# Zero fill in 14 parts, a load-only SyncE, ScalarE evicting and storing, shared experts and gathers moved

**Trace summary.** How to read it: one execution, slowest core, us unless ns; L and a number is a source line. 1 busy time by engine, 2 the same in 40 slices (tenths; PEclk the granted TensorE clock), 3 DMA queues, 4 the chain that set the end, 5 groups by cost and what they waited for, 6 DMA issues and landing times. The chain is left out here.

```text
span 1367.0 us, 21810 instructions
## 1 busy us (share of the span) xinstructions
PE 865.8 (63%) x6782; PEld 465.9 (34%) x6782; DVE 862.5 (63%) x2612; ACT 532.2 (39%) x899; POOL 539.6 (39%) x569
## 2 busy tenths in 40 slices
PE   5186999999999535666666203989953466566500
PEld 3021222222223323555555101435442455555400
DVE  7068999999985574454556445767647355455522
ACT  2053778878777212333233100553511233222200
POOL 4014255521102487720543571101268770154175
PEclk8565999999999857677656565788776778766655
DMA  7991012242000434766777251220071575677611
GB/s 196 309 281 54 20 48 67 67 103 69 4 1 2 181 137 97 176 156 145 157 161 150 70 144 33 73 72 26 2 287 44 130 199 143 134 167 159 151 54 54
DMA packets 266204, 154.49 MB, mean 113 GB/s; under 512 B 151920, under 2 KB 251888, under 8 KB 265328
## 3 DMA queue, kind: packets, MB, share of 16 engines
q1 hardware_dynamic: 221720, 103.72, 30.8%
q0 software_dynamic: 12288, 25.19, 6.8%
q10 hardware_dynamic: 32088, 24.19, 6.2%
HBM read 50.73 MB, written 72.55 MB: 90 GB/s over the span
## 5 line engine op out<-in xcount | busy, mean ns | idle before, releaser
L489 DVE TENSOR_REDUCE Aatt_mx<-Aatt_sc 128x1 f32<-128x512 f32 x439 | 273.1, 683 | 8.0 <-PE Aatt_sc L300 7.5
L423 ACT ACTIVATE Aatt_prob<-Aatt_st 128x1024 f32<-128x1024 f32 x256 | 247.7, 1022 | 67.3 <-PE Aatt_st L313 66.3
L300 PE MATMUL Aatt_sc<-ks,qs 48*128 48x512 bf16 x496 | 155.0, 411 | 28.2 <-DVE Aatt_mx L489 11.8
L325 PE MATMUL Aatt_pv<-Aatt_prob,vg 128*32 128x512 f32 x1024 | 139.0, 615 | 0.6 <-ACT Aatt_prob L423 0.6
L1960 PE MATMUL M1ex_gu<-M1ex_first,M1ex_rows_in 128*128 x224 | 65.0, 291 | 85.0 <-DMA M1ex_rows_in<-slots_in 82.0
L1960 PE MATMUL M2ex_gu<-M2ex_first,M2ex_rows_in 128*128 x224 | 61.0, 274 | 85.5 <-DMA M2ex_rows_in<-slots_in 82.6
L313 PE MATMUL Aatt_st<-qs,ks 51*128 51x512 bf16 x512 | 105.7, 389 | 4.0 <-ACT Aatt_prob L423 2.6
L300 PEld LDWEIGHTS Aatt_sc<-ks,qs 48*128 48x128 bf16 x496 | 36.1, 94 | 201.7 <-DVE Aatt_mx L489 167.3
L827 DVE CUSTOM_DVE_ANT_0 Batt_sc<-Batt_sc,mask 128x160 f32<-128x160 f32 (+1 forms) x256 | 75.3, 347 | 34.1 <-PE Batt_sc L655 32.8
L2095 DVE SCALAR_TENSOR_TENSOR M1ex_hid<-M1ex_gu,unscale,M1ex_sil 128x256 f32<-128x256 f32 x56 | 27.1, 483 | 110.6 <-ACT M1ex_sil L2045 110.2
L2095 DVE SCALAR_TENSOR_TENSOR M2ex_hid<-M2ex_gu,unscale,M2ex_sil 128x256 f32<-128x256 f32 x56 | 27.1, 483 | 109.0 <-ACT M2ex_sil L2045 108.9
(11 more groups left out here) (551 smaller groups left out, 2266.3 us busy)
## 6 DMA issues: line engine op xcount, KB each, us to landing
slots_out<-vn SPq DMA_DIRECT2D x112, 256.0 KB, 2.6
slots_in<-zero ACTq DMA_DIRECT2D x2, 7168.0 KB, 57.6
u<-second SPq DMA_DIRECT2D x4, 2048.0 KB, 16.6
first<-split_cut SPq DMA_DIRECT2D x6, 704.0 KB, 6.5
M1ex_first<-first SPq DMA_DIRECT2D x1, 4096.0 KB, 13.6
M2ex_first<-first SPq DMA_DIRECT2D x1, 4096.0 KB, 13.3
qs<-stack SPq DMA_DIRECT2D x32, 96.0 KB
ks<-stack SPq DMA_DIRECT2D x30, 96.0 KB
```

The source lines that it names most:

```text
L300: mm = pe.matmul(sc_bank(n, i), queries, ks[k][rows, jp, h * CH:(h + 1) * CH], start=True, stop=kind != "excess")
L325: mm = pe.matmul(pv[32 * j:32 * j + 32, :], vg[k][:, kc, j, :], prob[(2 * s + j % PAIR) % 4][:, j // PAIR, :], start=kc == 0, stop=kc == T ...
L423: act.activation(prob[e % 4][:, :, :].rearrange("p a c -> p (a c)"), st[pr][:, :, :].rearrange("p a c -> p (a c)"), ACT.Exp, scale=SCALE). ...
L489: ins = dve.tensor_reduce(mx[k][:, m, h:h + 1], scores, AX.X, ALU.max)
```

**Timings so far.**

| what | value |
|---|---|
| median of 3 runs (lowest to highest) | 1371.31 us (1360.02 to 1374.13) |
| the profiled execution: its time, its span | 1368.78 us, 1367.0 us |
| busy share: PE, DVE, ACT, POOL | 63%, 63%, 39%, 39% |
| mean granted TensorE clock | 0.748 |

**Computes.**

```python
x = x + attn_a(layernorm(x))      # 16 heads of width 8, full softmax over 1024 keys
x = x + moe(layernorm(x))
x = x + attn_b(layernorm(x))      # same heads, causal band of 32 keys
x = x + moe(layernorm(x))

def moe(x):                       # T = 2048 rows, 64 experts of inner width 64, top 6 of 4 out of 8 groups
    shared = silu(x @ sg_w.T) * (x @ su_w.T) @ sd_w.T          # inner width 128
    scores = sigmoid(x @ gate_w.T) + gate_bias
    group_mask = top 4 groups by their maximum
    topk_w, topk_i = top_k(scores * group_mask, 6);  topk_w /= topk_w.sum() + 1e-8
    h = silu(einsum('th,eih->eti', x, eg_w)) * einsum('th,eih->eti', x, eu_w)
    return shared + einsum('te,eti,ehi->th', comb, h, ed_w)    # comb: topk_w at topk_i
```

**Modification.** The zero fill of `slots_in` is no longer two DMAs at the start of full attention, but 14 of a seventh of that size each, two in every pair of full attention but the first. In the expert phases SyncE only loads quads, the ring of loaded quads grows from 3 to 5 and that of results from 3 to 4. The copy of the result out of PSUM goes from VectorE to ScalarE, and the store's issue from SyncE's to ScalarE's queue. The shared experts' chunks are interleaved with the norm and routing of the second batch ahead of the quads. In the first expert layer the gathers and additions of the last 4 of 16 tiles move into the start of banded attention, ahead of the norm of the second batch there. `send` buffers and `xhl` become common to both layers for this (left out below).

```diff
--- before.py
+++ after.py
@@ -395,9 +395,13 @@
         @block.scalar
         def _(act):
             act.sem_inc(exp_done, FREE)
-            for rows in env.slots_in:
-                act.dma_start(rows.rearrange("(p a) c -> p a c", p=P),
-                              env.zero[:, :].rearrange("p (a c) -> p a c", a=1).to_broadcast([P, BLOCKS, 2 * C])).then_inc(env.zeroed, 16)
+
+            def zero_rows(part):
+                b, i = part // (ZERO_PARTS // B), part % (ZERO_PARTS // B)
+                many = B * BLOCKS // ZERO_PARTS
+                act.dma_start(env.slots_in[b][i * many * P:(i + 1) * many * P, :].rearrange("(p a) c -> p a c", p=P),
+                              env.zero[:, :].rearrange("p (a c) -> p a c", a=1).to_broadcast([P, many, 2 * C])
+                              ).then_inc(env.zeroed, 16)
 
...
@@ -455,6 +459,8 @@
                     act.wait_ge(pv_done, ONE + n * STEPS + s)
                     if s == TB:
                         sums_out(n, 0)
+                    if n and s in (3, 11):
+                        zero_rows(2 * (n - 1) + (s > TB))
                     for off, kk, blk in score_blocks(s, k, nxt, nxt2):
                         above(n + off, blk)
                     for pr in range(2):
...
+        late = range(TB + EARLY, 2 * TB)
+        rows_back = {j: sb(f"rows_back{j}", [P, SLOTS, C], F32) for j in late}
+        gathered = {j: sem(f"gathered{j}") for j in late}
+        combine_step, combined = sem("combine_step"), sem("combined")
...
 
             copy_v(0, 0)
+            for j in late[:3]:
+                gather_tile(pool, env, j, rows_back[j], gathered[j])
             cut_max(0, 0)
+            for j in late[3:]:
+                gather_tile(pool, env, j, rows_back[j], gathered[j])
 
...
@@ -635,10 +649,10 @@
                     pool.wait_ge(pv_done, ONE + n * STEPS)
                     pool.sem_inc(env.pool_passed, 1)
                     copy_v(n + 1, (k + 1) % 3)
+                if nxt:
+                    cut_max(n + 1, (k + 1) % 3)
                 if n == 0:
                     rest_of(norm_of_batch_gpsimd(pool, env, n2))
-                if nxt:
-                    cut_max(n + 1, (k + 1) % 3)
...
 
             def second_batch():
+                for _ in late:
+                    yield
+                    yield
                 yield from norm_of_batch_tensor(pe, env, n2, bank)
                 yield from qkv_tensor(pe, env, n2, v2, bank)
...
 
             def second_batch():
+                for i, j in enumerate(late):
+                    dve.wait_ge(gathered[j], 16 * SLOTS)
+                    combine_tile(dve, env, j, rows_back[j], combine_step, (SLOTS - 1) * i, combined)
+                    yield
+                    yield
+                dve.wait_ge(combined, len(late))
                 yield from norm_of_batch_vector(dve, env, n2, 1)
                 yield from qkv_vector(dve, env, v2, bank, 1)
...
+ZERO_PARTS = 2 * (NG - 1)
...
 def scatter_rows(pool, env, send, b):
 
 
-    pool.wait_ge(env.zeroed, 16 * B)
+    pool.wait_ge(env.zeroed, 16 * ZERO_PARTS)
...
 
 
-X_RING, OUT_RING, BACK_RING = 3, 3, 3
+X_RING, OUT_RING, BACK_RING = 5, 4, 3
+EARLY = 4
 GROUP = 4
 ALL_SENT = 16 * TB * SLOTS
+
+
+SHARED_FROM = OUT_SLOTS + NORM_SLOTS + 6
+
+
+def beside_shared(before, shared):
+
+
+    def chunks(b):
+        for c in range(2 * b, 2 * b + 2):
+            yield from shared(c)
+
+    first, second = chunks(0), chunks(1)
+    for slot in range(OUT_SLOTS + NORM_SLOTS + ROUTE_SLOTS + 4):
+        next(before, None)
+        next(first, None)
+        if slot >= SHARED_FROM:
+            next(second, None)
+    for part in (before, first, second):
+        rest_of(part)
+
+
+def gather_tile(pool, env, j, rows, done):
+
+
+    for k in range(SLOTS):
+        pool.indirect_dma_start(rows[:, k, :], None, env.slots_out[j // TB], bass.IndirectOffsetOnAxis(
+            ap=env.sends[j // TB].index[:, j % TB, k:k + 1].bitcast(U32), axis=0)).then_inc(done, 16)
+
+
+def combine_tile(dve, env, j, rows, step, before, done):
+
+
+    for k in range(SLOTS):
+        if k:
+            dve.wait_ge(step, before + k)
+        dve.scalar_tensor_tensor(env.x[:, j, :], rows[:, k, :], env.sends[j // TB].weight[:, j % TB, k:k + 1],
+                                 env.x[:, j, :], ALU.mult, ALU.add).then_inc(done if k == SLOTS - 1 else step, 1)
 
...
                                        env.slots_in[b][g * CH:(g + 1) * CH, :]).then_inc(rows_loaded[i % X_RING], 16)
 
-            def store_quad(i):
-                b, g = i // QUADS, i % QUADS
-                sp.wait_ge(y_out, i + 1)
-                sp.dma_start(env.slots_out[b][g * CH:(g + 1) * CH, :].rearrange("(a p) c -> p a c", p=P),
-                             rows_out[i % OUT_RING].rearrange("p (a c) -> p a c", a=4)).then_inc(stored[i % OUT_RING], 16)
-
...
             sp.dma_start(second[:, E * P:2 * E * P], pairs[:, E * P:2 * E * P]).then_inc(second_in, 16)
-            for i in range(N + 5):
-                if i < N:
-                    load_quad(i)
-                if i >= 5:
-                    store_quad(i - 5)
...
-
-            def shared_back(c):
+                yield
+                yield
...
                 mm.then_inc(s_down, 1)
-
-            rest_of(out_tensor(pe, env, o, bank, 1))
-            rest_of(norm_of_batch_tensor(pe, env, n1, bank))
-            rest_of(route_tensor(pe, env, n1, q1, bank))
-            rest_of(dispatch_tensor(pe, env, q1, sends[1], bank))
-            for c in range(NC + 1):
-                if c < NC:
-                    shared(c)
-                if c:
-                    shared_back(c - 1)
+                yield
+                yield
+
+            def before():
+                yield from out_tensor(pe, env, o, bank, 1)
+                yield from norm_of_batch_tensor(pe, env, n1, bank)
+                yield from route_tensor(pe, env, n1, q1, bank)
+                yield from dispatch_tensor(pe, env, q1, sends[1], bank)
+
+            beside_shared(before(), shared)
...
+            def evict(i):
+                act.wait_ge(y_done, i + 1)
+                if i >= OUT_RING:
+                    act.wait_ge(stored[i % OUT_RING], 16 * (i // OUT_RING))
+                act.copy(rows_out[i % OUT_RING], y[i % 2][:, :]).then_inc(y_out, 1)
+
+            def store(i):
+                b, g = i // QUADS, i % QUADS
+                act.wait_ge(y_out, i + 1)
+                act.dma_start(env.slots_out[b][g * CH:(g + 1) * CH, :].rearrange("(a p) c -> p a c", p=P),
+                              rows_out[i % OUT_RING].rearrange("p (a c) -> p a c", a=4)).then_inc(stored[i % OUT_RING], 16)
+
...
-
-            rest_of(out_scalar(act, env, o, bank, 1))
-            rest_of(norm_of_batch_scalar(act, env, n1, bank))
-            rest_of(route_scalar(act, env, n1, q1, bank, 1))
-            for c in range(NC):
-                shared(c)
-            for i in range(N + 2):
+                yield
+                yield
+                yield
+
+            def before():
+                yield from out_scalar(act, env, o, bank, 1)
+                yield from norm_of_batch_scalar(act, env, n1, bank)
+                yield from route_scalar(act, env, n1, q1, bank, 1)
+
+            beside_shared(before(), shared)
+            for i in range(N + 5):
                 if i < N:
                     silu(i)
                 if 1 <= i < N + 1:
                     high_part(i - 1)
-                if i >= 2:
+                if i >= 5:
+                    store(i - 5)
+                if 2 <= i < N + 2:
                     copy_turned(i - 2)
+                if 4 <= i < N + 4:
+                    evict(i - 4)
...
-            def evict(i):
-                dve.wait_ge(y_done, i + 1)
-                if i >= OUT_RING:
-                    dve.wait_ge(stored[i % OUT_RING], 16 * (i // OUT_RING))
-                dve.tensor_copy(rows_out[i % OUT_RING], y[i % 2][:, :]).then_inc(y_out, 1)
-
...
-                    add_shared(c - 1)
+
+            def before():
+                yield from out_vector(dve, env, o, bank, 1)
+                dve.wait_ge(o.x_ready, ROUNDS_OUT)
+                yield from norm_of_batch_vector(dve, env, n1, 1)
+                yield from route_vector(dve, env, n1, q1, sends[1])
+                yield from dispatch_vector(dve, env, q1, sends[1], bank)
+
+            beside_shared(before(), shared)
...
+            for i in range(N + 3):
                 if i < N:
                     gate_times_up(i)
                 if 1 <= i < N + 1:
                     low_part(i - 1)
-                if i >= 4:
-                    evict(i - 4)
...
-            after = iter(())
             if not last:
                 dve.wait_ge(combined, TB)
-                after = norm_of_batch_vector(dve, env, n2, 0)
-                for _ in range(6):
-                    next(after)
-                combine(TB)
-                rest_of(after)
```

(76 more changed lines are left out.)

**Outcome.** Run time went down by 8.2%.

The changed kernel takes 1255.3 us (median of three runs, 1253.05 to 1260.94) against 1371.31 us: a ratio of 0.918, with a 95% interval of 0.909 to 0.928. The profiled execution spans 1259.2 us against 1367.0 us. Cut at the same events, the two traces give this account of the 107.8 us; the ends of each stretch are the starts of instructions in the traces.

The account below looks back on a forecast made before the run. The prediction took the two expert phases to be bounded by the arrival of quads. Its four terms, about -30, -74, -14 and -3 us, summed to -121 us, giving 1250 us, range 1205 to 1305.

Parts of the forecast that it names:

- The quads: Two expert phases: more loads in flight, period from 3.87 to 3.2 us per quad over 2 x 55 steps, about -74 us.
- the shared experts: Ahead of the quads: they leave TensorE's time there, which mostly hid under the scatters, about -3 us.
- The zero fill: Start of full attention: ScalarE's first work begins near 42 us instead of 73.22, about -30 us.
- The gathers: End of first expert layer: 24 fewer take 30 us off; banded attention gives back 12 and about 4, net -14 us.
- The rival: Expert phases: ScalarE's added copy and store limit each quad, 4.97 us period, near 1445 us; slower by over 1%: chance 0.04.

**Why the prediction was right in its total and wrong in two of its terms.**

The forecast was 1250 us within 1205 to 1305, as a sum of four terms; 1255.3 us was measured. That the total came so close is luck: two terms were wrong in opposite directions. The quads gained 32 us more than was forecast, and the shared experts cost 35 us where a gain of 3 was forecast.

**The main cause: SyncE's queue held the loads back.** The step said that a quad's load sat in program order behind the store of an earlier quad, and that without this more loads are in flight. That is shown. In the kernel before, each load in SyncE's program stood behind the store of a quad whose result is ready only one step earlier, and TensorE waited for loads 80.9 us in the second phase. SyncE stood 113.6 us of that phase at stores whose copy was not done; in the changed kernel it stands at no store, and 74.4 us for TensorE to free a buffer. With the store alone put back there, SyncE stood 112.4 us for the copy again, and the kernel took 1352.8 us in place of 1255.3 and 3.8 us per quad in place of 2.76; with three buffers in place of five it took 1262.2 us, with the copy again on VectorE 1267.5 us.

**Its size was the first failed term.** The step took 3.2 us per quad, -74 us, since the DMA engines, 6 to 8 tenths busy, would not let it fall far below 3 us. It fell to 2.76 us, and from the first load to the first gather of batch 1 the two phases lost 106.4 us. The DMA engines were not what set the new period: TensorE waited for a load once in each phase, and SyncE held loads back until TensorE freed a buffer. By the trace TensorE's own work set it: it was busy for 113.4 of 144 us of the second phase, and 29.3 of 152 us went into 12 waits at every fourth quad, where the code loads register values. That these waits are those loads is read from their place alone; no run took the loads away. The Trainium skill says on the page "Perfetto Trace Analysis", section "Identifying the Most-Contended Engine", that occupancy is misleading for DMA because there are 16 engines. This trace agrees: the mean DMA share was 0.88 to 1.10 in these stretches while no quad but the first was waited for.

**The shared experts were the second failed term.** The step gave -3 us, since their time mostly hid under the scatters. It looked at TensorE alone. Interleaved with the norm and the routing of the second batch they delayed VectorE's part of these, and GpSimd, which does steps of both in the middle of the first batch's scatter, waited 4.4 and 13.9 us in the first layer and 3.1 and 13.8 us in the second. The first quad load waits for the last scatter, so the stretch ahead of it grew by 18.0 and 17.5 us. With the shared experts behind the routing again both waits in the first layer are gone and the kernel took 1211.5 us: this part of the change costs 44 us, of which these stretches show 34. Another 6 us lie in banded attention, at a higher granted clock (0.79 against 0.74), and are not shown to be its doing. Put behind, the shared experts delayed nothing that the trace shows.

**The zero fill** was forecast at -30 us, since the second of two 7 MB fills held ScalarE's queue for 38 us. The first exponential came 36.5 us earlier, and the fill put back in two DMAs cost 37 us. The mechanism was right, its size a little small: ScalarE's first work came at 36.6 us, where the step took it for near 42.

**The gathers** were forecast at -14 us: 30 off the end of the first expert layer, 12 back through the later cut of the maxima, 4 through the later second batch. The first two were seen, with 29.7 us less and the cut 12.3 us later. But banded attention itself was longer too, 157.3 us against 139.6. Without the move it took 145.3 us and the kernel 1261.5 us, which the measurement cannot tell from 1255.3. Nor are the 17.7 us by which its eight pairs grew all the move's: the granted clock there was 0.74 in the changed kernel's profile, and runs that keep the move at 0.79 to 0.83 took 148.5 to 152.4 us. So the move costs the pairs 3 to 7 us, and with 30.5 us gained and 11.1 lost ahead of them these single traces give it 12 to 16 us, near the forecast; the whole times show 6 us, within their spread. The other 6 us between the pairs without the move and those of the kernel before are not explained.

**The rival**, ScalarE as the limit with its added copy and store, did not come: TensorE was the limit, and ScalarE was busy 16 to 19 of 30 us there. With the copy put back on VectorE each phase was 8 us longer, not shorter.

On the store's new queue: the Trainium skill, "DMA: Bandwidth & Descriptors", section "Issuing engines are not separate DMA queues", says that starting DMAs from several engines saves only the time that the sequencer takes to start them. Here the move saved more than that: issuing a store took SyncE 0.36 us, about 20 us for the 56 stores of a phase, but with the store put back SyncE stood another 112.4 us of the second phase for the copies ahead of its stores, with the next load behind each.

**What to carry to other kernels.**

Keep a load out of any program that also holds stores waiting for results: the store's wait is the load's wait, and a deeper ring behind it brought at most 8 us of 231 here as long as that wait stayed. To move work into a gap of one engine, follow all engines that the neighbouring work uses, down to the one that feeds the next long transfer; here a gap on TensorE was filled at the cost of VectorE's, and GpSimd's scatter paid 18 us in each layer. A start-up fill that no one needs soon belongs in small parts beside later work, and not ahead of a compute engine's first instruction.

**What the runs showed of the hardware that had not been expected.**

The issue of a DMA is not short by itself. Of two fills of 7 MB on one queue the first was issued in 0.63 us and the second in 38.44 us, and ScalarE did nothing meanwhile; 14 parts of 1 MB took 0.54 to 0.63 us each. The parts are spread over 267 us and land in 5.3 us (the median), so nothing here shows whether their size or the time between them keeps the issue short.

In the expert phases TensorE's granted clock was higher once it waited less. With the waits for loads gone it rose in the middle of the first phase from 0.73 to 0.84 of the full 2.4 GHz, and the mean of the first gate and up matmul went from 291 to 260 ns over that phase. In the second phase, between its first and last load, TensorE's waits for loads and at the register loads fell from 77.4 to 33.4 us (the part of the first wait that lies ahead of the first load left out), while the stretch fell by 60.1 us (211.9 to 151.8). TensorE's busy time there fell from 134.0 to 117.0 us: in part because loads run further ahead, so that fewer matmuls lie in the stretch (1184 records against 1273), and in part because each took less, 0.099 against 0.105 us.

The same kernel code took longer at a lower granted clock in banded attention: its exponentials spanned 160.5 us at 0.74 and 148.5 us at 0.83, in two kernels that do not differ there.
